# Padding two small loads to 80 rows, storing the result in four pieces, and turning token blocks with rounded matmuls, in an eight-core vision tower

## The chip, the cores and the metric

The kernel runs on all 8 cores of one Trainium2 chip. Every core runs the same program on its own four images of a batch of 32, and the cores exchange nothing. A core has a matrix engine (TensorE, in the rows PE, with its weight loads as PEld), a vector engine (DVE), a scalar engine (ACT), GpSimd (POOL) and a sync engine (SP). SP, ACT and POOL can put transfers into queues that 16 DMA engines work off. The metric is the device time, in microseconds, of the slowest of the eight cores. Lower is better.

## The reference, cut to what matters

Four layers of a small vision transformer, each an attention-like part and a feed-forward part with residual sums, on tokens of width 256. Every image has 36 patches and a class token, 37 tokens. The change touches how the tokens are made and the last feed-forward part, a mixture in which each of 8 experts works on 128 slots.

```python
h = patches @ W.T + b                 # 36 patches of 768 values, width 256
h = concat(cls_token, h) + pos_embed  # 37 tokens
...                                   # L0, L1, L2, L3: attention and feed-forward
# the last feed-forward part, L3
logits = einsum('bnd,esd->bnes', rmsnorm(x), rmsnorm(slot_embeds))
dispatch = softmax(logits, axis=1)    # over the tokens
combine = softmax(logits.reshape(b, n, e * s), axis=-1)
slots = einsum('bnd,bnes->besd', xn, dispatch)
hid = gelu(einsum('besd,edh->besh', slots, w1) + b1)
eo = einsum('besh,ehd->besd', hid, w2) + b2
out = einsum('bmd,bnm->bnd', eo, combine)
return h + out
```

## The kernel before, in words

The four images of a core are 148 token columns. Where tokens lie on partitions, two images make a tile of 74 rows, and there are two tiles. The program is a chain of stages. Each is a block in which every engine has its own instruction list and the engines wait for each other by semaphores. Most stages end in a barrier of all engines. Almost all weights come in a few packed tensors, and the expert weights in a ring of four buffers. All transfers are issued by SP, in the order in which the program asks for them.

**The first stage** is `tokens`. SP asks for the identity matrix, then for the patches and their weights in two halves, then for `tok_rows` (74 rows that hold the bias or class token and the position embedding, side by side), and then for four packs, among them `rows74`, which is 74 rows high. TensorE first runs 13 matmuls on zeros (`keep_warm`, L131), waits for each half of the loads and projects the patches (L235). VectorE sums the two halves of `tok_rows` (L248) when they have landed, and then adds that sum to the projection of each of the two tiles (L252). The next stage normalises `h`, turns it (L341) and starts the first attention with the projections at L427. TensorE runs 11 more zero matmuls ahead of L341.

**The last stage with arithmetic** is `soft_experts`. For each expert e and each image s (32 steps) there are two halves. `raise_pair` (L2058) first computes w1 times the tokens for the expert. ACT rounds the result (`split_high`, L2146) and DVE writes the remainder (`split_low`, L2178) into `upT`, in the rounded type F32R. `turn` (L2070) turns four blocks of `upT` of 128 x 111 per half with the transpose instruction: the block is the loaded weight and the identity the moving operand. ACT (half 0) and DVE (half 1) copy the turned block out of PSUM into `up` (`keep_up`, L2133), `raise_slots` (L2082) multiplies it by the dispatch weights, ACT applies the gelu (L2155), `draw` (L2092) takes the result back to the tokens, DVE copies it (`keep_back`, L2187), and `lower` (L2102) applies w2. TensorE's list is `raise_slots(i)`, `turn(i + 2)`, and then, depending on i, `draw`, `raise_pair` of the next expert and `lower` of the last.

**The store** is one transfer of both tiles of `h`, issued by SP, which then waits for it. It is the end of the program.

The rounded type F32R is used for matmuls in other places too: the `spread` matmuls of the first attention (L436), the mask (L770) and `raise_slots` (L2082). A plain float32 matmul leaves two records in the trace, and a transpose or an F32R matmul one. The operand types in a row are printed as f32 for both.

Of the kernel before, what the change touches and what calls it, by code (L numbers as in the profile page):

```python
# [6 lines left out]
F32 = mybir.dt.float32  # L7


F32R = mybir.dt.float32r  # L10
ACT = mybir.ActivationFunctionType
# [6 lines left out]
SEQ = 2  # L18
ROWS = SEQ * T
TILES = NSEQ // SEQ  # L20
COLS = ROWS * TILES
D = 256
KD = D // 128
E = 8
# [13 lines left out]
                    "l3a_wgk2": (16, D), "l0a_ob": (1, D), "l1a_bO": (1, D), "l2a_A_log": (8, 1), "l2a_dt_bias": (8, 1)}),  # L38
    "rows74": (ROWS, {"l0f_gb": (ROWS, 8), "l1f_gb": (ROWS, 10), "l2f_gb": (ROWS, 8), "mask": (ROWS, 4 * ROWS),
                      "l2a_causal": (ROWS, 4 * ROWS), "l2a_D": (ROWS, 512), "l1a_join": (65, 8, 33), "l1a_bq": (32, 1),  # L40
# [154 lines left out]
def tokens(nc, m, dram, matrices):  # L195
# [3 lines left out]
    with ExitStack() as ctx:  # L199
        patches = m.sbuf(ctx, "tok_patches", [128, K, COLS])  # L200
        w = m.sbuf(ctx, "tok_w", [128, K, D])
        rows = m.sbuf(ctx, "tok_rows", [ROWS, 2, D])
        base, pos = rows[:, 0, :], rows[:, 1, :]
        loaded = [m.sem(f"tok_loaded{i}") for i in range(2)]
# [8 lines left out]
        with m.block() as block:  # L213
            @block.sync
            def _(sp):
                sp.dma_start(m.ident[:, :], dram["c_ident"]).then_inc(const_loaded, 16)
                for i in range(2):
                    own = slice(i * K // 2, (i + 1) * K // 2)
                    sp.dma_start(patches[:, own, :], dram["tok_patches"][:, own, :]).then_inc(loaded[i], 16)
                    sp.dma_start(w[:, own, :], dram["tok_w"][:, own, :]).then_inc(loaded[i], 16)  # L220
                sp.dma_start(rows[:, :, :], dram["tok_rows"]).then_inc(base_loaded, 16)
                m.load(sp, "l0a")
                m.load(sp, "rows16")
                m.load(sp, "l1")
                m.load(sp, "rows74")
# [28 lines left out]
            @block.scalar  # L254
            def _(act):
                act.wait_ge(const_loaded, 16)
                matrices.scalar(act)
# [1739 lines left out]
def soft_experts(nc, m, to_slots, combT, csumT, mean_scale, out_scale):  # L1997
# [11 lines left out]
    with ExitStack() as ctx:  # L2009
        upT = m.sbuf(ctx, "l3f_upT", [128, 2, KF, NSEQ, PARTS, T], F32R)  # L2010
        up = m.sbuf(ctx, "l3f_up", [STACK, 2, F], F32R)
        hid = m.sbuf(ctx, "l3f_hid", [128, 2, F])
        backT = m.sbuf(ctx, "l3f_backT", [128, 2, KF, COLS])
# [21 lines left out]
        with m.block() as block:  # L2035
# [7 lines left out]
            def _(pe):  # L2043
# [18 lines left out]
                def turn(i):  # L2062
# [6 lines left out]
                    for q in range(KH):  # L2069
                        mm = nc.tensor.transpose(m.ps[:STACK, 2 + half, q * 128:(q + 1) * 128],  # L2070
                                                 upT[:, e % 2, half * KH + q, s, :, :].rearrange("p c t -> p (c t)").bitcast(F32),
                                                 m.ident[:, :])
                    mm.then_inc(S["turned"], 1)
# [34 lines left out]
                for pair in range(KH):  # L2108
                    raise_pair(0, pair)
                turn(0)  # L2110
                turn(1)
# [23 lines left out]
            @block.scalar  # L2135
            def _(act):
                m.wait_loaded(act, "l3f")

# [77 lines left out]
def store(nc, m, out):  # L2216
    rows = out.rearrange("b t d -> (b t) d")
    with m.block() as block:
        @block.sync
        def _(sp):  # L2220
            sp.dma_start(rows.rearrange("(t p) d -> p t d", p=ROWS), m.h[:, :, :]).then_inc(m.out_stored, 16)
            sp.wait_ge(m.out_stored, 16)

# [41 lines left out]
def arranged(x):  # L2265
# [18 lines left out]
    pos = a["L0_tok_pos_embed"].reshape(T, D)  # L2284
    out["tok_rows"] = np.stack([np.concatenate([v] * SEQ) for v in (one, pos)], axis=1)

# [98 lines left out]
```

## Time and profile before

| | |
|---|---|
| median of the 2 runs | 542.48 us (531.85 and 553.11) |
| the profiled execution | 534.15 us |
| its span, core 2, the slowest | 532.2 us |
| spans of the eight cores | 526.3 to 532.2 us |
| TensorE busy, matmul records | 474.0 us (89%) |
| VectorE, ScalarE, GpSimd busy | 206.9, 192.9 and 46.4 us |
| moved by DMA | 48.49 MB |
| last stage with arithmetic | about 352.7 to 526.2 us |

The span is the time from the first to the last instruction of a core. The execution's own time is 1.95 us more than the span of its slowest core. Busy time says where an engine had work, not what set the end. For that one looks at what each engine waited for in the stretch in question. Starts in a timeline row are counted from the start of the span.

### The profile page before, as it was taken

The numbers are of one execution on the slowest core, as the hardware profiler recorded it, in microseconds if no ns is written. First come the engines' busy times: TensorE is split into PE (matmuls) and PEld (weight loads), VectorE is DVE, ScalarE is ACT, GpSimd is POOL, SyncE is SP. The second block draws the span as 40 slices with busy tenths as digits, with TensorE's granted clock in tenths as the row PEclk, the third lists the DMA queues.
The fourth block names the chain that finished last, engine by engine and source line by source line (L and its number), as shares of the span: only waits on it lengthen the run. The fifth ranks groups of instructions, "written<-read, shape, count | busy, mean of one in ns | idle before, by whom it ended". The sixth has DMA issues, their size and how long they took to land. (4 is left out here: it accounts for less than half of the span.)

```text
span 532.2 us, 8770 instructions; the slowest of 8 cores (526.3 to 532.2 us)
## 1 busy us (share of the span) xinstructions
PE 474.0 (89%) x3396; PEld 424.7 (80%) x3396; DVE 206.9 (39%) x521; ACT 192.9 (36%) x427; POOL 46.4 (9%) x48
## 2 busy tenths in 40 slices
PE   7798979997987889999977867889999999999993
PEld 6666966886646679999976756488999999999993
DVE  0373233234543533632323963534333333333321
ACT  3211012000561515343507311448646455454430
POOL 0071000001002103100000531110000000000000
PEclk9799786779879998999998988969999999999998
DMA  8970069003600000475772000000004304310000
GB/s 213 331 231 33 1 212 339 6 1 112 229 1 1 1 1 2 158 248 228 283 243 108 1 0 1 0 1 2 1 1 159 129 31 159 107 54 1 1 1 11
DMA packets 7142, 48.49 MB, mean 91 GB/s; under 512 B 774, under 2 KB 1306, under 8 KB 1710
## 3 DMA queue, kind: packets, MB, share of 16 engines
q1 hardware_dynamic: 7102, 47.94, 26.6%
q8 instruction: 27, 0.44, 0.3%
q14 instruction: 13, 0.11, 0.1%
HBM read 47.79 MB, written 0.15 MB: 90 GB/s over the span
## 5 line engine op out<-in xcount | busy, mean ns | idle before, releaser
L131 PE MATMUL ps<-warm 128*128 128x128 f32 x390 | 59.2, 315 | 17.0 <-PEq L92 8.9
L131 PEld LDWEIGHTS ps<-warm 128*128 128x128 f32 x390 | 55.4, 226 | 20.9 <-issue 19.7
L2155 ACT ACTIVATE l3f_hid<-ps,l3f_mean_scale 128x512 f32<-128x512 f32 x64 | 44.3, 692 | 54.9 <-PE ps L2082 54.9
L2092 PE MATMUL ps<-l3f_combT,l3f_hid 128*128 128x37 f32 x512 | 60.0, 275 | 0.0
L2092 PEld LDWEIGHTS ps<-l3f_combT,l3f_hid 128*128 128x128 f32 x512 | 59.8, 192 | 0.0
L2178 DVE SCALAR_TENSOR_TENSOR l3f_upT<-ps,pack_l3f,l3f_upT 128x148 fp32r<-128x148 f32 x64 | 20.8, 367 | 68.1 <-ACT l3f_upT L2146 68.1
L2058 PE MATMUL ps<-xT,ring 128*128 128x148 f32 x256 | 40.6, 307 | 0.0
L2070 PEld LDWEIGHTS ps<-ident,l3f_upT 128*111 128x111 f32 x256 | 36.5, 176 | 4.9 <-DVE l3f_upT L2178 1.5
L2070 PE MATMUL ps<-ident,l3f_upT 128*111 128x128 f32 x256 | 38.6, 272 | 1.2 <-DVE l3f_upT L2178 1.2
L2102 PE MATMUL ps<-l3f_backT,ring 128*128 128x148 f32 x256 | 38.2, 294 | 0.7 <-DVE l3f_backT L2187 0.7
L2146 ACT ACTIVATE l3f_upT<-ps,pack_l3f 128x296 fp32r<-128x296 f32 x64 | 29.2, 512 | 22.3 <-PE ps L2058 22.2
L2058 PEld LDWEIGHTS ps<-xT,ring 128*128 128x128 f32 x256 | 36.4, 203 | 0.5 <-issue 0.3
L1458 PE MATMUL ps<-xT,ring 128*128 128x148 f32 x256 | 35.1, 298 | 0.0
L1497 DVE TENSOR_TENSOR l2m_hid<-l2m_act_out,l2m_share 128x148 f32<-128x148 f32 x64 | 19.9, 312 | 38.5 <-ACT l2m_act_out L1480 38.1
L2102 PEld LDWEIGHTS ps<-l3f_backT,ring 128*128 128x128 f32 x256 | 33.8, 190 | 0.8 <-issue 0.7
L1458 PEld LDWEIGHTS ps<-xT,ring 128*128 128x128 f32 x256 | 34.3, 198 | 0.2 <-issue 0.2
L1444 PE MATMUL ps<-l2m_hid,ring 128*128 128x148 f32 x256 | 33.4, 289 | 0.0
L1444 PEld LDWEIGHTS ps<-l2m_hid,ring 128*128 128x128 f32 x256 | 32.7, 190 | 0.0
L2082 PE MATMUL ps<-l3f_up,l3f_to_slots 111*128 111x512 f32 x64 | 31.3, 489 | 0.0
L1480 ACT ACTIVATE l2m_act_out<-ps,pack_l2f 128x148 f32<-128x148 f32 x64 | 24.3, 383 | 15.2 <-PE ps L1458 9.4
L2133 DVE CAST l3f_up<-ps 111x512 fp32r<-111x512 f32 x32 | 21.9, 686 | 19.9 <-PE ps L2070 19.4
L2187 DVE COPY l3f_backT<-ps 128x296 f32<-128x296 f32 x32 | 14.9, 467 | 22.9 <-PE ps L2092 22.8
(431 smaller groups left out, 665.0 us busy)
## 6 DMA issues: line engine op xcount, KB each, us to landing
ring<-in_experts_dram SPq DMA_DIRECT2D x36, 1024.0 KB, 7.4
pack_l2a<-in_pack_l2a_dram SPq DMA_DIRECT2D x1, 1684.0 KB, 30.9
pack_l<-in_pack_l_dram SPq DMA_DIRECT2D x1, 1662.0 KB, 17.1
pack_l3a<-in_pack_l3a_dram SPq DMA_DIRECT2D x1, 1299.0 KB, 11.8
pack_l2f<-in_pack_l2f_dram SPq DMA_DIRECT2D x1, 1072.0 KB, 21.4
pack_l3f<-in_pack_l3f_dram SPq DMA_DIRECT2D x1, 1058.0 KB, 14.0
pack_l0a<-in_pack_l0a_dram SPq DMA_DIRECT2D x1, 1025.0 KB, 13.7
tok_w<-in_tok_w_dram SPq DMA_DIRECT2D x2, 384.0 KB, 5.8
```

The costliest lines, as they stand in the source:

```text
L131: self.nc.tensor.matmul(self.ps[:, bank, :128], self.warm[:, :], self.warm[:, :], start=True, stop=True)
L1444: mm = nc.tensor.matmul(back.sums[:, d, :], w2(e)[:, f, d * 128:(d + 1) * 128], hid[:, e % 2, f, :], start=False, stop=(e == E - 1 and f = ...
L1458: mm = nc.tensor.matmul(m.ps[:, up_bank(c), :COLS], w1(e)[:, k, f * 128:(f + 1) * 128], m.xT[:, k, :], start=(k == 0), stop=(k == KD - 1))
L1480: nc.scalar.activation(act_out[:, c % 4, :], m.ps[:, up_bank(c), :COLS], ACT.Gelu_apprx_tanh, bias=b1[:, e, f:f + 1]).then_inc(S["gelued"], 1)
L2058: mm = nc.tensor.matmul(raised_token(e, f), w1(e)[:, k, f * 128:(f + 1) * 128], m.xT[:, k, :], start=(k == 0), stop=(k == KD - 1))
L2070: mm = nc.tensor.transpose(m.ps[:STACK, 2 + half, q * 128:(q + 1) * 128], upT[:, e % 2, half * KH + q, s, :, :].rearrange("p c t -> p (c t ...
L2082: nc.tensor.matmul(m.ps[:, half, :], to_slots[:STACK, e, s, :], up[:, n % 2, half * HALF:(half + 1) * HALF], start=True, stop=True).then_i ...
L2092: mm = nc.tensor.matmul(m.ps[:, 6, f * T:(f + 1) * T], hid[:, n % 2, f * 128:(f + 1) * 128], combT[:, e, s * T:(s + 1) * T], start=True, s ...
L2102: mm = nc.tensor.matmul(back.sums[:, d, :], w2(e)[:, f, d * 128:(d + 1) * 128], backT[:, e % 2, f, :], start=False, stop=(e == E - 1 and f ...
L2133: copy(up[:, n % 2, half * HALF:(half + 1) * HALF], m.ps[:STACK, 2 + half, :]).then_inc(up_kept[half], 1)
L2146: nc.scalar.activation(upT[:, e % 2, f, :, 0:PARTS:2, :], src, ACT.Identity, bias=b1[:, e, f:f + 1]).then_inc(S["high"], 1)
L2155: nc.scalar.activation(hid[:, n % 2, half * HALF:(half + 1) * HALF], m.ps[:, half, :], ACT.Gelu, scale=mean_scale[:, e, s:s + 1]).then_inc ...
```

## The change: what it does

It has four parts. `tok_rows` becomes 80 rows high, is issued by ACT as its first instruction, and no longer stands in SP's list. The pack `rows74` becomes 80 rows high, with six rows of zeros. The turn at L2070 becomes an ordinary matmul of F32R operands, for which ACT writes a rounded copy of the identity at the start of the stage; the wait for it stands ahead of the first turn. The store becomes four transfers, of 64 and of 10 rows for each tile, two issued by SP and two by ACT.

```diff
@@ PACKS
-    "rows74": (ROWS, {"l0f_gb": (ROWS, 8), "l1f_gb": (ROWS, 10), "l2f_gb": (ROWS, 8), "mask": (ROWS, 4 * ROWS),
+    "rows74": (PAD_ROWS, {"l0f_gb": (ROWS, 8), "l1f_gb": (ROWS, 10), "l2f_gb": (ROWS, 8), "mask": (ROWS, 4 * ROWS),
@@ tokens
-        rows = m.sbuf(ctx, "tok_rows", [ROWS, 2, D])
-        base, pos = rows[:, 0, :], rows[:, 1, :]
+        rows = m.sbuf(ctx, "tok_rows", [PAD_ROWS, 2, D])
+        base, pos = rows[:ROWS, 0, :], rows[:ROWS, 1, :]
...
-                sp.dma_start(rows[:, :, :], dram["tok_rows"]).then_inc(base_loaded, 16)
...
             @block.scalar
             def _(act):
+                act.dma_start(rows[:, :, :], dram["tok_rows"]).then_inc(base_loaded, 16)
                 act.wait_ge(const_loaded, 16)
@@ soft_experts
+        ident = m.sbuf(ctx, "l3f_ident", [128, 128], F32R)
+        ident_rounded = m.sem("l3f_ident_rounded")
...
                     for q in range(KH):
-                        mm = nc.tensor.transpose(m.ps[:STACK, 2 + half, q * 128:(q + 1) * 128],
-                                                 upT[:, e % 2, half * KH + q, s, :, :].rearrange("p c t -> p (c t)").bitcast(F32),
-                                                 m.ident[:, :])
+                        mm = nc.tensor.matmul(m.ps[:STACK, 2 + half, q * 128:(q + 1) * 128],
+                                              upT[:, e % 2, half * KH + q, s, :, :].rearrange("p c t -> p (c t)"),
+                                              ident[:, :], start=True, stop=True)
...
+                pe.wait_ge(ident_rounded, 1)
                 turn(0)
...
             def _(act):
+                nc.scalar.activation(ident[:, :], m.ident[:, :], ACT.Copy).then_inc(ident_rounded, 1)
                 m.wait_loaded(act, "l3f")
@@ store
+    parts = [(slice(0, EVEN), t) for t in range(TILES)] + [(slice(EVEN, ROWS), t) for t in range(TILES)]
...
-            sp.dma_start(rows.rearrange("(t p) d -> p t d", p=ROWS), m.h[:, :, :]).then_inc(m.out_stored, 16)
-            sp.wait_ge(m.out_stored, 16)
+            for own, t in parts[0::2]:
+                store_part(sp, own, t)
+            sp.wait_ge(m.out_stored, 16 * len(parts))
+
+        @block.scalar
+        def _(act):
+            for own, t in parts[1::2]:
+                store_part(act, own, t)
```

The instruction lists show two places. First the start of the program. This is SP's list before, with `pack_l` for the pack `l1` and `pack_rows` for `rows16` and `rows74`:

```order
L216 DMA ident<-in_c_ident_dram 128x128
L219 DMA tok_patches<-in_tok_patches_dram 128x444
L220 DMA tok_w<-in_tok_w_dram 128x768
L219 DMA tok_patches<-in_tok_patches_dram 128x444
L220 DMA tok_w<-in_tok_w_dram 128x768
L221 DMA tok_rows<-in_tok_rows_dram 74x512
L110 DMA pack_l0a<-in_pack_l0a_dram 128x2050
L110 DMA pack_rows<-in_pack_rows_dram 16x2818
L110 DMA pack_l<-in_pack_l_dram 128x3324
L110 DMA pack_rows<-in_pack_rows_dram 74x1396
```

The load of `tok_rows` leaves this list, where it stood sixth, and the last row becomes 80x1396. It is now at the head of ACT's list, ahead of the table load:

```order
L254 UNCONDITIONAL_BRANCH
L256 DMA tok_rows<-in_tok_rows_dram 80x512
L178 ACT_TABLE_LOAD
L178 ACTIVATE spread<-ident 128x128 x16
L214 UNCONDITIONAL_BRANCH
```

In the changed kernel nothing on ACT stands ahead of that load but the branch into the block.

The second place is the end of ACT's list in the changed kernel, where the copy of the last sums is followed by two stores. SP's list ends with two of the same shapes, where it had one of 74x2x256:

```order
L657 ACTIVATE l3f_sumsT<-ps 128x296
L2038 UNCONDITIONAL_BRANCH
L2236 UNCONDITIONAL_BRANCH
L2227 DMA out_0_dram<-h 64x256
L2227 DMA out_0_dram<-h 10x256
```

Each of the two queues has one 64-row store ahead of one 10-row store. TensorE's order is the same as before everywhere.

## Rows read from the trace of the kernel before

**Rows 1.** The page: the chain that ended last, shares of the span by line.
```profile
PE ps L2092 10%; PE ps L2058 7%; PE ps L2102 6%; PE ps L2070 5%; PE ps L2082 3%; PE ps L2046 0%; ACT l3f_upT L2146 0%; DVE l3f_upT L2178 0%; PE ps L662 0%; DVE h L675 0%; DVE l3f_backT L2187 0%; ACT l3f_sumsT L656 0%; DVEq L2035 0%
```

**Rows 2.** Timeline of core 2, start: start us, length us, engine, instruction [idle before].
```profile
0.73 1.28 ACT L177 ACT_TABLE_LOAD   x1 [0.73 <-PEq L2376]
...
3.08 0.33 SPq L221 DMA_DIRECT2D tok_rows<-in_tok_rows_dram  x1
...
6.62 5.47 PE L235 MATMUL ps<-tok_w,tok_patches 128*74 128x256 f32 x24 [0.67 <-DMA tok_w<-in_tok_w_dram]
...
14.10 0.42 DVE L248 TENSOR_TENSOR tok_rows<-tok_rows 74x256 f32<-74x256 f32 x1 [10.35 <-DMA tok_rows<-in_tok_rows_dram]
14.56 0.75 DVE L252 TENSOR_TENSOR h<-ps,tok_rows 74x256 f32<-74x256 f32 x2
...
15.70 5.03 PE L131 MATMUL ps<-warm 128*128 128x128 f32 x22 [3.61 <-PEq L213]
...
21.63 2.33 PE L427 MATMUL ps<-xT,pack_l0a 128*128 128x148 f32 x16 [0.41 <-DVE xT L323]
```

**Rows 3.** Timeline of core 6, the same place.
```profile
15.02 0.75 DVE L252 TENSOR_TENSOR h<-ps,tok_rows 74x256 f32<-74x256 f32 x2
16.15 2.69 PE L131 MATMUL ps<-warm 128*128 128x128 f32 x22 [3.24 <-PEq L213]
...
19.66 2.28 PE L427 MATMUL ps<-xT,pack_l0a 128*128 128x148 f32 x16 [0.41 <-DVE xT L323]
```

**Rows 4.** Stretches of core 2: length, busy by engine, PEclk, DMA share, GB/s.
```profile
5.00:12.00 7.00, 6.33 (x33) 4.07 (x31) 0.00 (x0) 0.91 (x5) 0.00 (x0) 1.00 1.09 302
12.00:14.00 2.00, 0.09 (x1) 0.00 (x0) 0.00 (x0) 0.00 (x0) 0.00 (x0) 1.00 0.77 167
...
15.00:21.00 6.00, 5.30 (x26) 5.33 (x26) 2.17 (x8) 0.00 (x0) 0.70 (x1) 0.50 0.99 375
...
380.00:500.00 120.00, 120.00 (x982) 117.38 (x981) 41.79 (x95) 62.39 (x118) 0.00 (x0) 1.00 0.20 71
527.00:531.00 4.00, 0.00 (x0) 0.00 (x0) 0.00 (x0) 0.00 (x0) 0.00 (x0) 0.50 0.12 36
```

**Rows 5.** Waits between 16 and 60 us: total us, times, longest us.
```profile
ACT mask_rounded L956 <- DMA pack_rows<-in_pack_rows_dram: 7.7, 1, 7.7
```

**Rows 6.** DMA issues of the first 16 us: KB, us to landing.
```profile
pack_l0a<-in_pack_l0a_dram SPq DMA_DIRECT2D x1, 1025.0 KB, 13.7
...
ident<-in_c_ident_dram SPq DMA_DIRECT2D x1, 64.0 KB, 1.9
```

**Rows 7.** Timeline of TensorE, matmuls, in the last stage with arithmetic.
```profile
505.69 0.60 PE L2070 MATMUL ps<-ident,l3f_upT 128*111 128x128 f32 x4
506.13 1.87 PE L2092 MATMUL ps<-l3f_combT,l3f_hid 128*128 128x37 f32 x16
```

**Rows 8.** Groups by line: count, busy us, mean ns of one.
```profile
L2092 PEld LDWEIGHTS ps<-l3f_combT,l3f_hid 128*128 128x128 f32 x512 | 59.8, 192 | 0.0
L2070 PE MATMUL ps<-ident,l3f_upT 128*111 128x128 f32 x256 | 38.6, 272 | 1.2 <-DVE l3f_upT L2178 1.2
L2082 PEld LDWEIGHTS ps<-l3f_up,l3f_to_slots 111*128 111x128 f32 x64 | 12.2, 190 | 0.0
```

**Rows 9.** Timeline of TensorE's weight loads, at two places.
```profile
506.02 1.86 PEld L2092 LDWEIGHTS ps<-l3f_combT,l3f_hid 128*128 128x128 f32 x16
...
30.31 1.10 PEld L928 LDWEIGHTS ps<-pack_l 128*65 128x65 f32 x16
```

**Rows 10.** Timeline of TensorE: two F32R matmuls of 304 columns.
```profile
30.16 0.30 PE L436 MATMUL ps<-l0a_stepsT_hi,spread 128*128 128x304 f32 x1
30.31 0.30 PE L436 MATMUL ps<-l0a_stepsT_lo,spread 128*128 128x304 f32 x1
```

**Rows 11.** Timeline of core 2, the end.
```profile
525.30 0.87 DVE L675 SCALAR_TENSOR_TENSOR h<-ps,l3f_out_scale,h 74x256 f32<-74x256 f32 x2 [5.59 <-PE ps L662]
526.51 0.29 SPq L2221 DMA_DIRECT2D out_dram<-h  x1
```

More of the change, by code:

```diff
@@ L21 @@
 COLS = ROWS * TILES
+PAD_ROWS = 80
 D = 256
@@ L2216, in store, with store_part @@
 def store(nc, m, out):
-    rows = out.rearrange("b t d -> (b t) d")
+    tiles = out.rearrange("b t d -> (b t) d").rearrange("(t p) d -> p t d", p=ROWS)
+    EVEN = 64
+    parts = [(slice(0, EVEN), t) for t in range(TILES)] + [(slice(EVEN, ROWS), t) for t in range(TILES)]
+    def store_part(eng, own, t):
+        eng.dma_start(tiles[own, t, :], m.h[own, t, :]).then_inc(m.out_stored, 16)
     with m.block() as block:
@@ L2284, in arranged @@
     pos = a["L0_tok_pos_embed"].reshape(T, D)
-    out["tok_rows"] = np.stack([np.concatenate([v] * SEQ) for v in (one, pos)], axis=1)
+    out["tok_rows"] = np.zeros((PAD_ROWS, 2, D), np.float32)
+    out["tok_rows"][:ROWS] = np.stack([np.concatenate([v] * SEQ) for v in (one, pos)], axis=1)
     out["c_ident"] = np.eye(128, dtype=np.float32)
```

## The prediction

> **What bounds the kernel now.** I read the chain of waits first. All that it follows lies in the last stage with arithmetic, on TensorE, and the turn (L2070) is 5% of the span in it [rows 1]. Between 380 and 500 us TensorE is busy for all of 120 us at a granted clock of 1.00, which is the 2.4 GHz level, while ACT is at 62.39 and DVE at 41.79 [rows 4]. So there TensorE's own work sets the pace, and what is cut from it comes off the end. The chain says nothing of the start, so I read the timelines of the first 22 us on core 2, the slowest, and on core 6 [rows 2, 3]: there DVE waits 10.35 us for `tok_rows`, and everything else waits for DVE. Then I read the end, where one store stands alone [rows 11]. Last I looked for other waits on a transfer: between 16 and 60 us there is one, ACT for the pack `rows74` [rows 5].
>
> **The start, the wait for `tok_rows`.** The projection (L235) begins at 6.62 and its records end at 12.09. The wait for `tok_rows` ends at 14.10, and the adds run from 14.56 to 15.31 [rows 2]. In the changed kernel the base is summed long before the projection ends. The add of tile 0 then runs while tile 1 is projected, and one add of about 0.4 us, half of 0.75, follows the projection: 12.1 + 0.4 = 12.5, which is 2.8 us earlier. Against that, `tok_rows` now goes ahead of the patches: 160 KB at the 302 GB/s of the stretch from 5 to 12 us [rows 4] take 0.5 us, by which the projection starts later. The net gain is 2.3 us, and by the bounds between 1.0 (if the loads suffer three times that) and 2.8. Moving the issue costs nothing else. SP's list is shorter by one issue of 0.33 us. ACT's table load began at 0.73 and lasts 1.28; it starts some 0.4 later and ends about when the identity lands, 0.74 + 1.9 [rows 2, 6], and what ACT makes then is wanted only after 21 us. The next load wanted is the pack `l0a`, which landed at 3.45 + 13.7 = 17.2 [rows 6]. It is asked for behind everything that the projection needs, and must be there when L427 starts, some 17 to 18 us in the changed kernel. I take it as in time, since the load ahead of it that was slow, `tok_rows` with 11 us for 148 KB, is now spread out; if it came no earlier than now, it would cost at most about 0.5 us.
>
> That a load of 148 KB took 11 us while 64 KB took 1.9 [rows 2, 6] shows in the store as well: of 4 us the 16 DMA engines are busy for a share of 0.12, two engines' worth, at 36 GB/s [rows 4]. The Trainium skill, in "DMA: Bandwidth & Descriptors", section on why a DMA increments its semaphore by 16, says that a transfer is split over the largest number of engines up to 16 that divides the slowest dimension on both sides. That is 2 for 74 rows, 16 for 64 or 80, and 10 for 10. By that rule, the trace agrees at 74.
>
> **The start, the clock.** On core 2 TensorE idles from 12.09 to 15.70 at clock 1.00 still, and then runs at 0.50, the 1.2 GHz level, from 15 to 21 us [rows 2, 4]. The 22 records of zero matmuls take 5.03 us, and L427 begins 7.07 us after the first add. On core 6 the idle time was 3.24 us, the same records take 2.69, and L427 begins 4.64 us after the first add [rows 3]. So the fall costs 2.4 us, on the cores that have it. In the changed kernel the idle time is about 0.4 for the add and 0.4 for the change of block, some 1 us, and I expect no fall. Core 2 gains 2.4, core 6 nothing. The slowest core of the changed kernel may be another one, so I count 1.5, bounds 0 and 2.4.
>
> **The pack `rows74`.** ACT waits 7.7 us for it [rows 5], but what ACT makes of it is used by the second attention, far behind, and no other engine waits for ACT there. DVE reads a bias from it, later still. The transfer gets quicker and the gain is nothing. What covers it is the whole first attention.
>
> **The turn.** There are 256 of these matmuls, four in each of 64 halves [rows 8]. Four take 0.60 us with the last alone 0.272, so they start (0.60 - 0.272) / 3 = 0.109 apart [rows 7, 8]. As F32R matmuls they stream the same 128 columns, and load the same 111 columns as weights. What would bind next is the weight load. Loads of 128 columns follow each other (1.86 - 0.192) / 15 = 0.111 apart [rows 8, 9], and loads of 65 columns, with about 0.14 for one, (1.10 - 0.14) / 15 = 0.064 [rows 9]. On that line 111 columns take 0.098. An F32R weight load of 128 columns is no shorter than a float32 one, 190 ns against 192 [rows 8], so I put them on the same line. Three of the four intervals shrink by 11 ns. The fourth is followed by a load of 128 columns of the next group and stays at 0.111. The first load of a group is hidden behind `raise_slots` as it is now. That makes 3 x 11 = 33 ns for a half, and for 64 halves 2.1 us.
>
> The trace has no F32R matmul of 128 columns, so I bound it. F32R matmuls of 304 columns start 0.15 apart [rows 10], and a shorter one can't be slower: at worst it costs 256 x 0.04 = 10 us more. The best is the pace of the small loads, 0.06: 256 x 0.05 = 12.5 us less. I take the value from the weight loads, since theirs are the rows nearest in shape. The rounded identity costs ACT one copy of 128 x 128 at the start of the stage, where it waits for `raise_pair` anyway, and TensorE's wait for it stands behind 16 matmuls. Nothing is queued on it. ACT and DVE copy what was turned, with half of their time free; the copies keep their length, and at most a few ns per half of the gain would turn into waiting for them.
>
> **The store.** The adds end at 526.17, SP issues at 526.51, and the span ends at 532.2 [rows 11]: 5.7 us. In the changed kernel each queue issues twice, the second some 0.4 us behind the first, at 526.9. A transfer of 64 KB landed in 1.9 us from its issue [rows 6], and those of 64 KB and 10 KB are no larger: 528.8. From the last traffic of the old store, at about 531.3, to the end are some 0.9 us, which stay: 529.7. The gain is 2.5 us, with bounds 1.5 (if four transfers hinder each other) and 3.5 (if they land in half of the 1.9).
>
> Against using two queues speaks the Trainium skill, "DMA: Bandwidth & Descriptors", section "Issuing engines are not separate DMA queues": it saves only the time to issue. By that rule ACT's share in the store is worth two issues of 0.4 us, 0.8 us, which is already in the 2.5, and the rest comes from the shape of the pieces.
>
> **The sum.** 2.3 + 1.5 + 2.1 + 2.5 = 8.4 us. From the profiled execution's 534.15 that gives 525.7. The median of the two runs shown, 542.48, lies 8.3 above that execution, since one of them took 553.11; I forecast against the profiled one.
>
> **The rivals.**
>
> *The weight loads are quicker in F32R (7%).* Then the turns start 0.06 apart and 64 halves save 12.5 instead of 2.1: 515.3. For it speaks only that L436 alternates its loads without showing their pace. Against it stand the 190 and 192 ns. The Trainium skill, "TensorE: Matmul & The Clock Gate", section on weight-path modes, has a fast weight load for types other than FP32, but only with 128 weights, and here there are 111.
>
> *The start gives back what it gains (15%).* The patches land later by 1 to 1.5 us, with `tok_rows` and the identity in their way, and the clock falls elsewhere instead. The start is then worth 0.5 to 1, and the sum is 5: 529. For it speaks that the DMA engines are fully busy from 5 us on [rows 4].
>
> *The turn is no cheaper (20%).* If something in F32R makes a stream of 128 columns cost what a transpose costs, as 304 columns at 0.15 leave open, the turn is worth nothing or costs some, and the sum is 3 to 6: about 530.
>
> *The turn is split in two (4%).* A plain float32 matmul leaves two records of that length, as L2092 does with 512 for 256 matmuls [rows 7, 8]. If the chip treated this one as float32, 256 more records of 0.109 would add 28 us, and the time would be 534 - 6 + 28 = 556. It decides from about 0.066 more per turn on, where 17 us outweigh the 6.3 of the other parts by 2%. L2082 with 64 records for 64 matmuls speaks against it.
>
> **How the numbers follow.** My forecast, 525.7, has 54%. The range: the bounds of the small terms move it by 2 to 3 us, the first rival gives 515, the second and third 529 and 530, and which core is slowest adds a few us either way. The time reported may also be a median over runs as far apart as the two shown. From 517 to 538 two in ten are left out. A change of under 2%, 10.7 us, can't be told from none. Faster by more needs the small terms at their upper bounds (2.8 + 2.4 + 3.5 and the turn's 2.1 are 10.8) or the first rival: 0.25. Slower by more needs the last rival or something unseen: 0.05. Within 2%: 0.70.
>
> **What would show it.** In the timeline of the start, the sum of `tok_rows` should run before 6 us, the projection start by 7.3 on the core that had 6.62, the last add end near 12.6, and the zero matmuls of the next stage take 2.7 us. The wait of ACT for `rows74` should be gone or short. Turn groups should show 256 records, four in about 0.57 us. The last stage should be 2 us shorter. From the last add to the end there should be about 3.5 us, against 6.0. The forecast is wrong if the turn groups last longer or come twice, if the projection starts later than 8, or if a stretch between 30 and 350 us changes by more than the clock explains.

## The result

| | before | changed |
|---|---|---|
| median of the runs | 534.97 us (10 runs, 531.85 to 559.81) | 530.78 us (11 runs, 524.92 to 581.97) |
| the profiled execution | 534.15 us | 528.52 us |
| spans of the cores in it | 526.3 to 532.2 us | 515.8 to 526.7 us |

The ratio of the times is 0.9868, with a 95% interval from 0.9829 to 0.9908. The change makes the kernel 1.3% faster, some 7.0 us of the 534.15. That is more than the measurement's noise and less than the 2% from which a run is called faster. The ratio leaves out the executions in which one die ran at a lower clock, while the medians contain them, two of the ten and five of the eleven, so that one more such execution would have put the changed kernel's median at 548.10, its next time, instead of 530.78.

These are the lines of the changed kernel's page that answer to [rows 1], for core 5, now the slowest.

```profile
span 526.7 us, 8775 instructions; the slowest of 8 cores (515.8 to 526.7 us)
...
PEclk9999885978759997999998887989999999999999
...
q10 hardware_dynamic: 196, 0.24, 0.2%
...
PE ps L2095 11%; PE ps L2105 6%; PE ps L2061 6%; PE ps L2073 4%; PE ps L2085 3%; ACT l3f_upT L2151 0%; DVE l3f_upT L2183 0%; PE ps L2049 0%; PE ps L663 0%; DVE h L676 0%; DVE l3f_backT L2192 0%; ACT l3f_sumsT L657 0%; DVEq L2038 0%; DVEq L2181 0%; ACTq L2146 0%
```

The chain is still TensorE in the last stage, and the turn is 4% of the span in it where it was 5%. A second queue, q10, now carries 0.24 MB: `tok_rows` and half of the store. Each digit of the clock's row stands for some 13 us. The second one, of the stretch from 13 to 26 us, is a 9 where it was a 7.

**The start.** The timeline of core 5, to be read beside [rows 2].

```profile
0.74 0.42 ACTq L256 DMA_DIRECT2D tok_rows<-in_tok_rows_dram  x1
1.20 1.28 ACT L178 ACT_TABLE_LOAD   x1 [1.20 <-PEq L2394]
5.20 0.41 DVE L248 TENSOR_TENSOR tok_rows<-tok_rows 74x256 f32<-74x256 f32 x1
7.61 5.40 PE L235 MATMUL ps<-tok_w,tok_patches 128*74 128x256 f32 x24 [1.02 <-DMA tok_w<-in_tok_w_dram]
11.83 0.42 DVE L252 TENSOR_TENSOR h<-ps,tok_rows 74x256 f32<-74x256 f32 x1 [6.21 <-PE ps L235]
13.05 0.42 DVE L252 TENSOR_TENSOR h<-ps,tok_rows 74x256 f32<-74x256 f32 x1 [0.80 <-PE ps L235]
13.86 2.69 PE L132 MATMUL ps<-warm 128*128 128x128 f32 x22 [0.84 <-PEq L214]
17.37 2.28 PE L428 MATMUL ps<-xT,pack_l0a 128*128 128x148 f32 x16 [0.41 <-DVE xT L324]
```

The base is summed at 5.20. The two adds stand apart, each waiting for TensorE and not for a load, and one of 0.42 follows the projection. TensorE idles 0.84 us ahead of the zero matmuls, and these take 2.69.

**The turn.** TensorE's matmuls, first in the kernel before (core 2) and then in the changed one (core 5), over the same sequence: slots, turn, draw, slots.

```profile
510.51 0.49 PE L2082 MATMUL ps<-l3f_up,l3f_to_slots 111*128 111x512 f32 x1
510.84 0.60 PE L2070 MATMUL ps<-ident,l3f_upT 128*111 128x128 f32 x4
511.27 1.87 PE L2092 MATMUL ps<-l3f_combT,l3f_hid 128*128 128x37 f32 x16
512.98 0.48 PE L2082 MATMUL ps<-l3f_up,l3f_to_slots 111*128 111x512 f32 x1
```

```profile
507.57 0.50 PE L2085 MATMUL ps<-l3f_up,l3f_to_slots 111*128 111x512 f32 x1
507.91 0.52 PE L2073 MATMUL ps<-l3f_ident,l3f_upT 128*111 128x128 f32 x4
508.26 1.92 PE L2095 MATMUL ps<-l3f_combT,l3f_hid 128*128 128x37 f32 x16
510.01 0.48 PE L2085 MATMUL ps<-l3f_up,l3f_to_slots 111*128 111x512 f32 x1
```

From turn to draw the distance fell from 0.43 to 0.35 us, but from one `raise_slots` to the next only from 2.47 to 2.44. So the matmul records alone would promise too much: of the 0.08 us that they move up, 0.05 come back within the draw. The weight loads of the same two stretches (PEld) show what set the pace, first before and then changed.

```profile
510.61 0.63 PEld L2070 LDWEIGHTS ps<-ident,l3f_upT 128*111 128x111 f32 x4
511.17 1.86 PEld L2092 LDWEIGHTS ps<-l3f_combT,l3f_hid 128*128 128x128 f32 x16
```

```profile
507.67 0.61 PEld L2073 LDWEIGHTS ps<-l3f_ident,l3f_upT 128*111 128x111 f32 x4
508.20 1.87 PEld L2095 LDWEIGHTS ps<-l3f_combT,l3f_hid 128*128 128x128 f32 x16
```

From the turn's first load to the draw's first it is 0.56 us before and 0.53 now, 0.03 less per half. Over the 64 halves, the loads of a group, from the second on, start 0.096 to 0.098 apart where they started 0.108 to 0.112 apart (medians). The length of a single load did not change, 177 ns against 176, while a matmul record got 20 ns shorter:

```profile
L2070 PEld LDWEIGHTS ps<-ident,l3f_upT 128*111 128x111 f32 x256 | 36.5, 176 | 4.9 <-DVE l3f_upT L2178 1.5
L2073 PEld LDWEIGHTS ps<-l3f_ident,l3f_upT 128*111 128x111 f32 x256 | 35.0, 177 | 5.0 <-DVE l3f_upT L2183 1.5
L2073 PE MATMUL ps<-l3f_ident,l3f_upT 128*111 128x128 f32 x256 | 33.3, 252 | 1.3 <-DVE l3f_upT L2183 1.3
```

**The end**, beside [rows 11].

```profile
522.33 0.87 DVE L676 SCALAR_TENSOR_TENSOR h<-ps,l3f_out_scale,h 74x256 f32<-74x256 f32 x2 [5.59 <-PE ps L663]
523.54 1.22 SPq L2227 DMA_DIRECT2D out_dram<-h  x2
523.55 1.54 ACTq L2227 DMA_DIRECT2D out_dram<-h  x2
```

From the end of the adds, 523.20, to the end of the span are 3.53 us, against 6.0.

**Where it came from.** The same marks can be read on all eight cores. The table has means of the eight, in us, for every kernel of this study. The last two columns vary by less than 0.1 between the cores, but for the end of `store_one_queue` (3.97 to 4.20) and of `two_queues` (6.76 to 6.96). In the column before the last, three cores are left out whose granted clock fell in the last stage: cores 6 and 7 of `store_one_queue` and core 4 of `store_two_pieces`. The 3.99 of `store_one_queue` is 3.90 on six cores and 4.29 on the two with the lowest clock.

| kernel | projection starts | last add ends | L427 starts | last add to L427 | first turn to last add of `h` | that to the end |
|---|---|---|---|---|---|---|
| before | 7.00 | 15.43 | 20.76 | 5.33 | 165.2 | 6.04 |
| changed | 7.76 | 14.04 | 17.94 | 3.90 | 163.15 | 3.50 |
| turn_only | 7.42 | 15.49 | 20.61 | 5.12 | 163.16 | 6.05 |
| first_unpadded | 8.68 | 16.25 | 20.15 | 3.90 | 165.2 | 6.03 |
| pad_in_place | 7.23 | 13.39 | 17.29 | 3.90 | 165.2 | 6.05 |
| warm_tokens | 7.22 | 15.51 | 19.78 | 4.27 | 165.2 | 6.05 |
| rows74_unpadded | 7.98 | 14.30 | 18.20 | 3.90 | 163.16 | 3.50 |
| store_one_queue | 7.97 | 14.08 | 18.07 | 3.99 | 163.15 | 4.08 |
| store_two_pieces | 7.84 | 14.29 | 18.19 | 3.90 | 163.15 | 3.29 |
| two_queues | 6.75 | 13.38 | 17.89 | 4.51 | 165.2 | 6.86 |
| in_place_two_pieces | 7.00 | 13.03 | 16.93 | 3.90 | 163.15 | 3.29 |
| changed_again | 7.80 | 14.38 | 18.28 | 3.90 | 163.15 | 3.50 |
| split_rounded | 8.53 | 15.03 | 18.93 | 3.90 | see below | 3.49 |

So, from one trace of each, the start gave 2.8 us (1.4 up to the last add, 1.4 behind it), the turn 2.05 and the store 2.5, 7.4 in all. The last two repeat to 0.1 us in every trace with the same turn or store. The start does not. Six of the kernels share the start of the changed one (in one of them only the last pack, `rows74`, is 74 rows high): their last add ends at 14.04 to 15.03 and L427 starts at 17.94 to 18.93, 14.35 and 18.27 as means, and the changed kernel's own trace is the earliest of the six. In the kernel before and `turn_only`, L427 starts at 20.76 and 20.61. By these means the start is worth 2.4 us and the sum is 7.0.

### The profile page after: what moved, and what is told of

Read it like the earlier page. It is cut to its first block and busy times, and to the rows that moved or that the text cites. A ratio compares the mean times of both kernels' runs of the same rounds, so it can differ in the third digit from the quotient of the medians.

```text
span 526.7 us, 8775 instructions; the slowest of 8 cores (515.8 to 526.7 us)
## 1 busy us (share of the span) xinstructions
PE 473.5 (90%) x3396; PEld 423.1 (80%) x3396; DVE 206.9 (39%) x521; ACT 193.9 (37%) x428; POOL 46.4 (9%) x48
## 5 line engine op out<-in xcount | busy, mean ns | idle before, releaser
L2095 PE MATMUL ps<-l3f_combT,l3f_hid 128*128 128x37 f32 x512 | 61.4, 278 | 0.0
L2061 PE MATMUL ps<-xT,ring 128*128 128x148 f32 x256 | 39.0, 296 | 0.8 <-DVE l3f_upT L2183 0.8
L2073 PEld LDWEIGHTS ps<-l3f_ident,l3f_upT 128*111 128x111 f32 x256 | 35.0, 177 | 5.0 <-DVE l3f_upT L2183 1.5
L1459 PE MATMUL ps<-xT,ring 128*128 128x148 f32 x256 | 35.5, 300 | 0.0
L1459 PEld LDWEIGHTS ps<-xT,ring 128*128 128x128 f32 x256 | 34.6, 200 | 0.3 <-issue 0.3
L2061 PEld LDWEIGHTS ps<-xT,ring 128*128 128x128 f32 x256 | 33.7, 190 | 1.2 <-DVE l3f_upT L2183 1.1
L2073 PE MATMUL ps<-l3f_ident,l3f_upT 128*111 128x128 f32 x256 | 33.3, 252 | 1.3 <-DVE l3f_upT L2183 1.3
## 6 DMA issues: line engine op xcount, KB each, us to landing
pack_l0a<-in_pack_l0a_dram SPq DMA_DIRECT2D x1, 1025.0 KB, 10.9
```

The source lines that it names most:

```text
L1459: mm = nc.tensor.matmul(m.ps[:, up_bank(c), :COLS], w1(e)[:, k, f * 128:(f + 1) * 128], m.xT[:, k, :], start=(k == 0), stop=(k == KD - 1))
L2061: mm = nc.tensor.matmul(raised_token(e, f), w1(e)[:, k, f * 128:(f + 1) * 128], m.xT[:, k, :], start=(k == 0), stop=(k == KD - 1))
L2073: mm = nc.tensor.matmul(m.ps[:STACK, 2 + half, q * 128:(q + 1) * 128], upT[:, e % 2, half * KH + q, s, :, :].rearrange("p c t -> p (c t)") ...
L2095: mm = nc.tensor.matmul(m.ps[:, 6, f * T:(f + 1) * T], hid[:, n % 2, f * 128:(f + 1) * 128], combT[:, e, s * T:(s + 1) * T], start=True, s ...
```

## The experiments

Each rests on the trace of one execution. What is compared are stretches of the trace, core by core or as means of the eight, since the whole time of a single execution moves by several microseconds with the clock.

### turn_only: the turn by itself

```diff
+                nc.scalar.activation(ident[:, :], m.ident[:, :], ACT.Copy).then_inc(ident_rounded, 1)
...
-                        mm = nc.tensor.transpose(...)
+                        mm = nc.tensor.matmul(..., ident[:, :], start=True, stop=True)
```

> The kernel before with nothing but the turn as rounded (F32R) matmuls. Theory A (the weight load of 111 columns binds, 0.098 us a turn): from the first turn to the end of the last add 163.2 us on every core, as in the changed kernel, against 165.2 before; the start and the end as before (last add of the tokens' stage near 15.4 as a mean of the cores, 6.0 us from the last add to the end of the span). Theory B (part of the 2.05 us comes from another part of the change, such as loads that no longer lag): between 163.3 and 165.2.

Measured: 163.16 us on average, 163.15 or 163.16 on each core, with the start and the end of the kernel before. The whole 2.05 us belongs to the turn.

### split_rounded: twice the weight loads, the same columns

```diff
-                        mm = nc.tensor.matmul(m.ps[..., q * 128:(q + 1) * 128], upT[...], ident[:, :], ...)
+                        for c in (0, 64):
+                            mm = nc.tensor.matmul(m.ps[..., q * 128 + c:q * 128 + c + 64], upT[...], ident[:, c:c + 64], ...)
```

> The changed kernel with each rounded turn split into two of 64 moving columns, which doubles the weight loads and keeps the columns streamed. Theory A (the weight load binds): four more loads of 0.098 in each of 64 halves, 25 us longer, so 188 us from the first turn to the end of the last add against 163.2. Theory B (the time of a turn lies in its stream of 128 columns or in the type): half as long a stream, 512 records about 0.05 apart, 163 to 165 us.

Measured: 200.8 us on core 4 and 223.6 to 236.4 on the seven others. Two things are in it. At full clock, the pace is the one that the weight load gives; core 4:

```profile
442.19 0.49 PE L2086 MATMUL ps<-l3f_up,l3f_to_slots 111*128 111x512 f32 x1
442.52 0.88 PE L2074 MATMUL ps<-l3f_ident,l3f_upT 128*111 128x64 f32 x8
443.23 1.25 PE L2061 MATMUL ps<-xT,ring 128*128 128x148 f32 x8
```

From the first turn to the next group it takes 0.71 us for eight, against 0.35 for four: 0.36 more for four more loads of 111 columns, and none saved by streams of half the length. For 64 halves that is 23 us, so about 186 us. Theory B, which had 163 to 165, is out. Nor is it the mere number of instructions, since loads of 65 columns with their matmuls follow each other 0.064 apart [rows 9], and these 0.09 to 0.10.

The rest is the clock, which neither theory had. These are two stretches of the same stage, core 4 and then core 0 (length, busy time of PE, PEld, DVE, ACT and POOL, granted clock, DMA share, GB/s):

```profile
400.00:425.00 25.00, 25.00 (x215) 24.49 (x214) 7.52 (x17) 11.03 (x20) 0.00 (x0) 1.00 0.23 85
```

```profile
374.00:400.00 26.00, 26.00 (x125) 25.38 (x124) 4.86 (x11) 7.42 (x13) 0.00 (x0) 0.52 0.00 1
```

TensorE is busy for all of both, and yet the granted clock of the second is 0.52, nearly all of it at the 1.2 GHz level. The changed kernel has 1.00 over the same stage. So the loads set the pace at full clock, and the clock fell here without idle time of TensorE in the 10 us ahead. The fall cost 15 us on core 4 and 37 or more on the others, over the 186 of the estimate. Why it fell isn't shown by this single kernel.

### first_unpadded and pad_in_place: order and height apart

The load first, at 74 rows:

```diff
-                sp.dma_start(rows[:, :, :], dram["tok_rows"]).then_inc(base_loaded, 16)
...
+                act.dma_start(rows[:, :, :], dram["tok_rows"]).then_inc(base_loaded, 16)
                 act.wait_ge(const_loaded, 16)
```

> The kernel before with tok_rows still 74 rows high, but issued first, by ACT. Theory A (74 rows go over two DMA engines, and 80 over all): the load takes 5 to 9 us instead of the 3.6 of the changed kernel, and since the patches wait for the same two engines the projection begins later than there, at 8.5 to 10 us as a mean of the cores against 7.8, and the last add ends at 14.5 to 16. Theory B (only the place in the order counted): the same times as the changed kernel, 7.8 and 14.0.

The load at 80 rows, in its old place:

```diff
-        rows = m.sbuf(ctx, "tok_rows", [ROWS, 2, D])
-        base, pos = rows[:, 0, :], rows[:, 1, :]
+        rows = m.sbuf(ctx, "tok_rows", [PAD_ROWS, 2, D])
+        base, pos = rows[:ROWS, 0, :], rows[:ROWS, 1, :]
```

> The kernel before with tok_rows 80 rows high, in its old place in SP's list, sixth. Theory A (the 11 us were two engines' worth of time): it lands before the projection ends, near 8 to 10 us, the projection begins as before at 7.0 as a mean of the cores, and the last add ends at 13.2 to 13.5, earlier than in the changed kernel (14.0). Theory B (only the place in the order counted): DVE still waits for it until after 13, and the last add ends near 15.

Core 0 of the first, and then of the second:

```profile
0.74 0.54 ACTq L255 DMA_DIRECT2D tok_rows<-in_tok_rows_dram  x1
6.88 0.42 DVE L247 TENSOR_TENSOR tok_rows<-tok_rows 74x256 f32<-74x256 f32 x1 [1.27 <-DMA tok_rows<-in_tok_rows_dram]
9.01 8.21 PE L234 MATMUL ps<-tok_w,tok_patches 128*74 128x256 f32 x24 [3.16 <-DMA tok_w<-in_tok_w_dram]
```

```profile
3.08 0.43 SPq L222 DMA_DIRECT2D tok_rows<-in_tok_rows_dram  x1
7.31 5.52 PE L236 MATMUL ps<-tok_w,tok_patches 128*74 128x256 f32 x24 [1.45 <-DMA tok_w<-in_tok_w_dram]
10.59 0.42 DVE L249 TENSOR_TENSOR tok_rows<-tok_rows 74x256 f32<-74x256 f32 x1 [6.65 <-DMA tok_rows<-in_tok_rows_dram]
12.87 0.42 DVE L253 TENSOR_TENSOR h<-ps,tok_rows 74x256 f32<-74x256 f32 x1 [0.81 <-PE ps L236]
```

At 74 rows in front, the load is there 6.1 us after its issue, against 3.6 for 80 rows, and the weights come so much later that the projection starts at 8.68 and the last add ends at 16.25, 0.8 us later than in the kernel before. At 80 rows in the old place it lands 7.5 us after its issue instead of 11, ahead of the projection's end, and the last add ends at 13.39. Both are theory A, though 16.25 lies above its 14.5 to 16. More than that: with the padded load in its old place the last add ends at 13.39 here and at 13.03 in `in_place_two_pieces`, and with the start of the change at 14.04 to 15.03. So it is 0.65 us better or more. The height brought all of the gain, and the place in front cost some of it. "In front" is also another queue here, ACT's, and the two were not taken apart.

### warm_tokens: keep TensorE busy during the wait

```diff
                         if i == 1:
                             mm.then_inc(projected, 1)
+                m.keep_warm(8)
```

> The kernel before with eight more zero matmuls (16 records) behind the projection, so that TensorE idles some 1.8 us less while DVE waits for tok_rows. Theory A (what stood between the last add and L427 was the granted clock): the last add ends as before, at 15.4 as a mean of the cores, the 22 zero records of the next stage take 2.7 us on every core, and L427 starts 3.9 us after the last add, as in the changed kernel, against 5.3 before. Theory B (that distance shrank because the pack l0a lands earlier in the changed kernel): it stays near 5.3.

Cores 0 and 5:

```profile
15.50 2.69 PE L131 MATMUL ps<-warm 128*128 128x128 f32 x22 [1.28 <-PEq L213]
```

```profile
16.92 4.32 PE L131 MATMUL ps<-warm 128*128 128x128 f32 x22 [2.51 <-PEq L213]
```

The last add ends where it did, at 15.51. L427 is not later for it but earlier, 19.78 against 20.76, with nothing changed in any load. On six cores, where TensorE was left idle for 0.6 to 1.45 us, the 22 records take 2.69 and L427 follows the last add by 3.9. On cores 3 and 5, still idle for 2.16 and 2.51, they take 4.2 and 4.3, and the distance is 5.4. So "on every core" failed, on just the cores where the remedy didn't reach, and theory A stands: the distance is the clock's. Before, seven cores of eight, idle for 2.1 to 4.0, had the fall, and core 6 with 3.24 had none [rows 3].

### rows74_unpadded: the pack at its old height

```diff
-    "rows74": (PAD_ROWS, {...
+    "rows74": (ROWS, {...
```

> The changed kernel with the pack rows74 at 74 rows again. Theory A (its landing is hidden): ACT's copy of the mask starts near 33 us again instead of 23.5, and nothing else moves: L427 3.9 us after the last add, 163.2 us from the first turn to the last add, 3.5 us to the end. Theory B (two lagging engines delay other loads that are waited for): a stretch behind the first attention gets 1 us or more longer than any core shows in the changed kernel.

Core 0:

```profile
32.98 0.45 ACT L957 ACTIVATE mask_rounded<-pack_rows 74x296 fp32r<-74x296 f32 x1 [9.57 <-DMA pack_rows<-in_pack_rows_dram]
```

The wait is back, 9.57 us long, and the mask's copy starts at 32.3 on average against 23.5. The stretches that were named are those of the changed kernel. From L427 to the first turn the cores need 333.3 to 344.0 us, and the longest is 1.3 above the longest of the changed kernel, where theory B had asked for 1 us. It is the core with the lowest granted clock, a mean of 0.919 over its span against 0.920 on that one, and from L427 to the first turn 0.876 against 0.881. Over the cores of all kernels here the stretch is longer the lower its clock is, and a line through them gives 1.1 us for that difference. So no gain of the padding shows, but one of up to about 1 us in this stretch could not be seen.

### store_one_queue, store_two_pieces and two_queues: the store

```diff
-            for own, t in parts[0::2]:
+            for own, t in parts:
                 store_part(sp, own, t)
```

> The changed kernel with all four stores issued by SP. Theory A (the second queue is worth its issue time): two issues on one queue took 1.14 to 1.22 us, so four end 1.0 to 1.2 later and the span ends 4.3 to 4.7 us after the last add, against 3.5. Theory B (landing sets the end, whoever issues): 3.5 to 3.7.

```diff
+            store_part(sp, slice(0, EVEN), slice(0, TILES))
...
+            store_part(act, slice(EVEN, ROWS), slice(0, TILES))
```

> The changed kernel with the store in two transfers, 64 rows of both tiles by SP and 10 rows of both tiles by ACT. Theory A (the second issue on each queue sets the end): each queue issues once, and the span ends 2.7 to 3.1 us after the last add, against 3.5. Theory B (landing sets the end): 3.4 to 3.6.

The third changes the start as well:

```diff
+                    sp.dma_start(patches[:, own, :], dram["tok_patches"][:, own, :]).then_inc(loaded[i], 16)
+                sp.dma_start(m.ident[:, :], dram["c_ident"]).then_inc(const_loaded, 16)
...
+                    act.dma_start(w[:, own, :], dram["tok_w"][:, own, :]).then_inc(loaded[i], 16)
+                act.dma_start(rows[:, :, :], dram["tok_rows"]).then_inc(base_loaded, 16)
...
+            sp.dma_start(rows[:ROWS, :], m.h[:, 0, :]).then_inc(m.out_stored, 16)
+            act.dma_start(rows[ROWS:, :], m.h[:, 1, :]).then_inc(m.out_stored, 16)
```

> The kernel before with its start and its store changed in another way. Start: SP issues the patches' two halves and then the identity, ACT the weights' two halves and then tok_rows, 80 rows high. If the start is bound by the time to issue and by what stands ahead of the first half, the projection begins at 6.2 to 6.8 as a mean of the cores, and the last add ends near 12.8 to 13.2, against 7.2 and 13.4 with the padded load in its old place. If it is bound by the DMA engines alone, it begins at 7.0 to 7.3. Store: two transfers of 74 rows, one tile each, one from SP and one from ACT. Theory A (74 rows go over two engines, whichever queue they come from): 5.7 to 6.1 us from the last add to the end, as before. Theory B (it was the one queue or the one transfer that was slow): 3.5 to 4.5.

The issues of the first on core 1, and of the second on core 1:

```profile
522.25 2.28 SPq L2227 DMA_DIRECT2D out_dram<-h  x4
```

```profile
518.92 0.73 SPq L2226 DMA_DIRECT2D out_dram<-h  x1
518.92 0.52 ACTq L2226 DMA_DIRECT2D out_dram<-h  x1
```

One queue ends 4.08 us after the last add, 0.58 later than two queues. Theory A's direction holds and its size doesn't: the last of the four issues ends 2.55 us after the last add as a mean of the cores, and ACT's second one in the changed kernel 1.93, so 0.6 later and not a microsecond. Two pieces end at 3.29, 0.2 earlier than four, which lies between the theories: SP's issuing got 0.5 us shorter, ACT's 1.0, and it brought 0.2. Two transfers of 74 rows from two queues end at 6.86, later than the single one. That is far from theory B and 0.8 above theory A's range, and why it is slower than one transfer stays open. So neither the second queue nor the smaller piece made the store fast, the height did. At 74 rows the DMA engines are busy for a share of 0.13 from 525.5 to 529.5 us on core 0, while that store runs, which is two engines' worth as before. The row of its last part has 0.08, since the traffic ends at 530.2:

```profile
527.30:531.30 4.00, 0.00 (x0) 0.00 (x0) 0.00 (x0) 0.00 (x0) 0.00 (x0) 0.50 0.08 27
```

The pages count the packets of each run, and the small ones tell the engines apart. First the kernel before, then the changed one:

```profile
DMA packets 7142, 48.49 MB, mean 91 GB/s; under 512 B 774, under 2 KB 1306, under 8 KB 1710
```

```profile
DMA packets 7233, 48.55 MB, mean 92 GB/s; under 512 B 852, under 2 KB 1384, under 8 KB 1800
```

Under 512 B there are 788 in `pad_in_place`, 838 in `rows74_unpadded`, 826 in `store_two_pieces` and 790 in `two_queues`. A load that goes from 74 to 80 rows brings 14 of them, for `tok_rows` (774 to 788) and for `rows74` (838 to 852). In `first_unpadded`, where only the queue and the place of the load differ, the count stays at 774. A second store of 74 rows brings 2 (788 to 790), four pieces bring 50 more than the single store (852 less 28 for the loads, against 774), and two pieces 24 more. If a transfer leaves one such packet on each engine that it uses, these differences come out only for 2 engines at 74 rows, 16 at 80, and 26 for 64 and 10 rows together. That the packets stand for engines is argued, the counts are measured.

The start of `two_queues`: the projection begins earlier, at 6.75, as expected of a start bound by issues, but the last add ends at 13.38, no earlier than in `pad_in_place` and not at 12.8 to 13.2, and L427 starts at 17.89. On core 0 the identity comes only at 10.9, and ACT's copies from it end at 14.20, 0.96 us behind the last add, for which the stage has to wait:

```profile
10.91 3.29 ACT L178 ACTIVATE spread<-ident 128x128 fp32r<-128x128 f32 x16 [7.48 <-DMA ident<-in_c_ident_dram]
```

What was put last became the new wait.

### in_place_two_pieces and changed_again: the better parts together

```diff
                     sp.dma_start(w[:, own, :], dram["tok_w"][:, own, :]).then_inc(loaded[i], 16)
+                sp.dma_start(rows[:, :, :], dram["tok_rows"]).then_inc(base_loaded, 16)
...
-                act.dma_start(rows[:, :, :], dram["tok_rows"]).then_inc(base_loaded, 16)
...
+            store_part(sp, slice(0, EVEN), slice(0, TILES))
...
+            store_part(act, slice(EVEN, ROWS), slice(0, TILES))
```

> The changed kernel with tok_rows, still 80 rows high, back in its old place in SP's list, and the store in two pieces (64 rows of both tiles by SP, 10 rows by ACT). From the single parts: L427 starts at 17.3 instead of 17.9 as a mean of the cores, and the span ends 3.3 us after the last add instead of 3.5, so 0.85 us less than the changed kernel, 0.16%, and a ratio of 0.985 to the kernel before. If the parts don't add up, the ratio is that of the changed kernel, 0.987, or above. The intervals will hardly tell the two apart; the stretches of the trace will.

> The changed kernel as it is, on the same chip and in the same rounds as the one above. Sum of the three parts (start 2.8, turn 2.05, store 2.5 us): 7.4 us of 534.5, ratio 0.986. If part of it is given back by the slowest core, which is set by where the granted clock falls in the middle, 0.987 to 0.990.

Both were timed more than once, 7 and 8 times, and no ratio can be drawn from them: of 11 executions of the kernel before on this chip, nine took 546 us and more. The lowest times are 525.56 for the combination, 527.28 for the changed kernel and 533.43 before, in the expected order, but these are single runs. The stretches do tell: L427 starts at 16.93 and the end follows the last add by 3.29, against 17.94 and 18.28 in the two traces of the changed kernel and 3.50, so at least 1.0 + 0.2 us less. That is a little more than the 0.85 expected. It is the better kernel by its trace. By its time this is not shown.

## Why the prediction was right, and where it was off

The time, 530.78 us, lies in the range of 517 to 538, with some luck: the next of the eleven times is 548.10, which is outside. That it is 1.3% faster, within the 2% that had the highest chance, doesn't depend on this. By terms:

**The turn** was forecast at 2.1 us and is 2.05. The step that took F32R's weight load as long as float32's, and the load as the next bound, is shown by `split_rounded` and by the loads themselves, which start 0.096 to 0.098 apart where the sum had 0.098. The records misled as a sign: four take 0.52 us and not the 0.57 that was named, since the second of a group starts only 0.06 behind the first. Their number stayed at 256. Of the rivals, the quick loads, the turn that is no cheaper and the turn split in two are all refuted by the one number of 163.15.

**The store** was forecast at 2.5 us and is 2.5, but by two errors that cancel. The second issue on a queue did not begin 0.4 us behind the first but 0.6. The two took 1.2 us together on SP and 1.5 on ACT. On core 5 SP's first begins at 523.54 and its second at 524.15. In turn, from the start of the second to the end of the span are only 2.6 us, against 1.9 for the landing and 0.9 for the rest. The second queue was put at 0.8 us and measured as 0.58. The Trainium skill, "DMA: Bandwidth & Descriptors", section "Issuing engines are not separate DMA queues", says that it saves only the time to issue; the trace agrees, 0.58 us being about the 0.6 by which the last issue ends later.

**The clock at the start** was put at 1.5 us, and the distance from the last add to L427 shrank by 1.4 as a mean of the cores. `warm_tokens` shows that it is the clock. The size was partly luck: 1.5 was picked between 0 and 2.4 because nobody could say which core would be the slowest, and not worked out as a mean.

**The wait for `tok_rows`** is the step that failed. It was put at 2.3 us, with 1.0 as its lower bound, and is 1.4, or 1.1 by the means over all traces with either start (14.35 against 15.48). Two causes. The delay of the projection was put at 0.5 us, the bytes by the rate, and is 0.76. The issues show it: the patches landed 5.2 us after their issue in place of 4.2, the weights 6.7 in place of 5.8 (medians of the two issues, each on the slowest core). And the slack was read on core 2, where the last add ended 3.2 us behind the projection's last record. As a mean over the cores it was 2.6 (15.43 against 12.79). The forecast's own signs fail here: on core 2 the projection started at 8.03, not by 7.3, and the last add ended at 14.37, not near 12.6. The prediction had named a start after 8 as what would make it wrong. The second rival, in which the start gives back what it gains, was right about the patches and wrong about the clock.

**The pack `rows74`** is worth nothing, as said.

Of the sum of 8.4 us 7.4 came by the two traces, or 7.0 by the means of all starts, and the ratio says 7.0, with an interval of some 5 to 9 us. Between L427 and the first turn, where nothing was changed, the cores need 331.3 to 342.7 us in the changed kernel and 333.4 to 339.4 before, and core 5, the slowest, is the one with 342.7. Two stretches of cores 5 and 6 show what differs there:

```profile
150.00:175.00 25.00, 20.05 (x112) 14.65 (x110) 11.54 (x30) 7.46 (x19) 5.63 (x6) 0.81 0.00 1
```

```profile
150.00:175.00 25.00, 20.86 (x145) 15.44 (x143) 12.43 (x35) 8.60 (x22) 5.63 (x6) 0.96 0.00 1
```

In the same 25 us one core has a clock of 0.81 and gets through 112 matmul records, and the other has 0.96 and gets through 145. The slowest core is the one with the least luck in this. The means of the profiled spans differ by 9.1 us, 7.4 from the three changed places and 1.7 from this middle, and yet the slowest cores differ by only 5.5.

## What to carry to other kernels

Look at the height of every small transfer before its place in a queue. A load or store of 74 rows kept two of 16 DMA engines busy here, and 80, or 64 and 10, did away with that; moving the padded load to the front cost 0.65 us or more, and the projection, which waits for the loads now behind it, began 0.5 us later (7.76 against 7.23). For a faster matmul of few columns, read how far apart the weight loads start; that is the floor, and here it left 2 us of a possible 12. And take a slack from the mean of the cores, not from the slowest one alone, which had 3.2 us here where the mean was 2.6. A start read from one trace is good to about half a microsecond, so repeat it before splitting it into terms.

## What the runs showed of the hardware that was not expected

- The granted clock fell while TensorE had no idle time at all. In `split_rounded` it was 0.52 over 26 us in which matmul records and weight loads filled 26.00 and 25.38 us, and seven of eight cores lost 37 us or more in the stage. In the changed kernel the clock is 1.00 over the same stage.
- Two transfers of 74 rows issued from two queues at once took longer than one of 148 KB from one queue, 6.86 us against 6.04 from the last add to the end.
- An issue took 0.29 us when it was alone [rows 11], and two stores of 64 and 10 rows took 1.14 to 1.23 us on SP and 1.54 to 1.62 on ACT.
